# A transformer block in one kernel: the next chunk's projection behind two tiles of gate and up products, its rows turned one down tile later

**Profile.** The page is one execution under the profiler, slowest core; times in us unless marked ns, Lnnn a source line. Parts: engine busy times, 40 slices in busy tenths (PEclk is TensorE's granted clock), DMA queues, the critical chain, the costliest instruction groups (busy, mean ns, idle before and its releaser), DMA issues.

```text
span 1354.6 us, 28638 instructions
## 1 busy us (share of the span) xinstructions
PE 1246.3 (92%) x11348; PEld 600.5 (44%) x11348; DVE 1104.0 (82%) x1526; ACT 873.3 (64%) x1734; POOL 382.0 (28%) x464
## 2 busy tenths in 40 slices
PE   4999988999999999999998999999898989989897
PEld 2665633333333333333333333333355555555554
DVE  5688778989999998998998898896277787877876
ACT  2655567888888888888887887888542333424333
POOL 3000012222122231222212212212154454535544
PEclk7999989999999999999999999999899999999999
DMA  5798421322213333131221221210112223232211
GB/s 194 245 284 255 168 79 49 91 55 65 81 52 100 92 102 92 49 99 49 68 80 49 71 76 50 81 44 23 62 55 93 94 63 122 66 102 85 80 61 47
DMA packets 130293, 124.36 MB, mean 92 GB/s; under 512 B 47456, under 2 KB 101216, under 8 KB 130160
## 3 DMA queue, kind: packets, MB, share of 16 engines
q1 hardware_dynamic: 130160, 122.54, 30.3%
HBM read 71.04 MB, written 50.86 MB: 90 GB/s over the span
## 4 chain that ended last, share of the span: by engine, by line
PE 74%; DVE 12%; ACT 7%; issue 3%; DMA 2%; SPq 1%; POOL 0%; DVEq 0%; POOLq 0%; ACTq 0%
PE ps L1319 18%; PE ps L1384 12%; PE ps L1302 12%; DVE row_max L969 6%; PE ps L1222 6%; PE ps L1336 5%; PE ps L1205 5%; PE ps L1397 5%; ACT probs L838 4%; PE ps L1227 4%; PE ps L1249 2%; DMA q_stack<-max_rows 2%; PE ps L1295 2%; SPq L555 1%; PE ps L1369 1%
## 5 line engine op out<-in xcount | busy, mean ns | idle before, releaser
L969 DVE TENSOR_REDUCE row_max<-ps 128x2 f32<-128x1024 f32 (+1 forms) x512 | 567.0, 1152 | 42.3 <-PE ps L1227 25.7
L838 ACT ACTIVATE probs<-ps 128x512 f32<-128x512 f32 (+1 forms) x1024 | 506.9, 591 | 96.4 <-PE ps L1302 96.1
L707 POOL TENSOR_SCALAR_AFFINE_SELECT probs<-probs 128x512 f32<-128x512 f32 x256 | 162.1, 635 | 624.5 <-ACT probs L838 534.5
L1319 PE MATMUL ps<-probs,v_ones 128*32 128x512 f32 (+3 forms) x3072 | 328.7, 500 | 10.3 <-issue 8.9
L1302 PE MATMUL ps<-q_stack,k_stack 50*128 50x512 f16 (+1 forms) x1024 | 309.5, 370 | 15.2 <-DMA q_stack<-max_rows 10.4
L1222 PE MATMUL ps<-k_stack,q_stack 48*128 48x512 f16 (+3 forms) x1536 | 305.9, 329 | 11.3 <-DVE row_max L969 10.7
L872 ACT ACTIVATE silu<-ps 128x512 f32<-128x512 f32 x96 | 57.3, 597 | 216.5 <-PE ps L1384 216.5
L1302 PEld LDWEIGHTS ps<-q_stack,k_stack 50*128 50x128 f16 x1024 | 88.4, 93 | 210.9 <-ACT probs L838 174.6
L735 POOL TENSOR_TENSOR h_lo<-h_sb,h_hi 128x512 f16<-128x512 f32 x96 | 119.3, 1248 | 189.9 <-ACT h_hi L880 189.9
L1227 PE MATMUL ps<-above,one_of_half 64*128 64x64 bf16 (+1 forms) x2048 | 165.8, 203 | 0.0
L966 DVE TENSOR_REDUCE row_max<-ps 128x4 f32<-128x1024 f32 (+1 forms) x128 | 122.2, 955 | 34.0 <-PE ps L1227 33.2
(11 more groups left out here) (125 smaller groups left out, 1500.1 us busy)
## 6 DMA issues: line engine op xcount, KB each, us to landing
x_sb<-in_L_attn_x SPq DMA_DIRECT2D x32, 512.0 KB, 5.2
qk_parts<-parts SPq DMA_DIRECT2D x64, 256.0 KB, 3.4
attn_t<-o_sb SPq DMA_DIRECT2D x64, 256.0 KB, 2.7
q_stack<-qk_parts SPq DMA_DIRECT2D x192, 64.0 KB, 2.3
k_stack<-qk_parts SPq DMA_DIRECT2D x192, 64.0 KB, 2.3
v_rows<-v_sb SPq DMA_DIRECT2D x16, 512.0 KB, 3.2
v_flat<-v_rows SPq DMA_DIRECT2D x32, 256.0 KB, 3.3
v_sb<-attn_t SPq DMA_DIRECT2D x32, 256.0 KB
```

The costliest lines, as they stand in the source:

```text
L707: pool.affine_select(out=tile, in_=tile, compare_op=ALU.is_ge, fill=0.0, base=0, pattern=[[0, HG], [1, P]], channel_multiplier=-1).then_in ...
L838: act.activation(tile[:, j, 0:w], ps[:, 4 + use % 3, 0:w], ACT.Exp, scale=scale_of_batch).then_inc(exp_done, 1)
L969: dve.tensor_reduce(row_max[:, half, :, p, qt], banks[:, :, 0:w], AX.X, ALU.max).then_inc(s_free, 1)
L1319: last = pe.matmul(ps[32 * j:32 * j + 32, 7, c0:c0 + w * P], v_ones[n % 2][:, kt, j, :], probs[(NS * n + s) % RING][:, j, 0:w * P], start= ...
```

**Timings so far.**

- time before, median of 3 runs: 1362.4 us (1361.49 to 1367.6)
- the profiled execution: 1357.08 us, of which its span is 1354.6 us
- mean granted clock over the span: 0.978
- TensorE busy: 1246.3 us (92%)
- VectorE busy: 1104.0 us (82%)
- ScalarE busy: 873.3 us (64%)
- GpSimd busy: 382.0 us (28%)
- chain that ended last, by engine: PE 74%, DVE 12%, ACT 7%, issue 3%, DMA 2%, SPq 1%

**Task.**

```python
qkv = x @ W_qkv.T                       # 8192 x 768
attn = softmax(causal(q @ k.T / 4))     # 16 heads of 16, 1024 keys
x = layernorm(x + (attn @ v) @ W_proj.T)
wg, wu, wd = w_gate / 127, w_up / 127, w_down / 127
h = silu(x @ wg.T) * (x @ wu.T)         # 8192 x 768
x = layernorm(x + h @ wd.T)
```

**Change tried.** Four places change. On TensorE the projection of the next chunk comes behind two tiles of gate and up products, no longer behind one, and the high and low rows of the next chunk are turned ahead of down tiles 2 and 4, no longer 1 and 3. On VectorE `hidden` of tile 1 comes ahead of the two `y_bank`. On GpSimd the `inverse_deviation` of the first norm comes ahead of `h_lo` of tile 3, no longer of tile 2. The operations themselves and their number stay.

```diff
-        TURN_HI, TURN_LO = 1, 3
+        TURN_HI, TURN_LO = 2, 4
...
             def chunk_c(c, has_prev, has_next):
                 for hc in range(HC):
-                    if hc == 2 and has_next:
+                    if hc == 3 and has_next:
                         inverse_deviation(0, ln1_step, c + 1)
...
                 if has_prev:
                     z_banks(c - 1, i + par - 1, npar)
                 hidden(c, 0)
+                hidden(c, 1)
                 if has_next:
                     y_bank(n, ni, npar, 0)
                     y_bank(n, ni, npar, 1)
-                hidden(c, 1)
...
                 for hc in range(HC):
-                    if hc == 1 and has_next:
+                    if hc == 2 and has_next:
                         pe.wait_ge(z_done, 2 * c + 2)
                         project(c + 1)
```

**Forecast.** It took a loop through all four engines as the bound, TensorE's wait being slack. Laps of 23.96 us without slow stretches and the end chunks summed to +3.2 us, on 1362.4: 1365.6 us, range 1359 to 1375.

**After the run.** The kernel now needs 1.1% less time.

The change makes the kernel about 1% faster, a small gain but clear of the noise: 1347.2 us (median of 4, 1344.8 to 1351.7) against 1361.95, ratio 0.989 with a 95% interval of 0.985 to 0.993. The same kernel timed again beside other experiments gave 1353.1 us against 1360.5, 0.993 (0.990 to 0.996). I had predicted 1365.6 us, in a range of 1359 to 1375.

A forecast was written before the change was run, and what follows sets the result against it.

The forecast's parts named there:

- arc 1: Feed-forward loop from Z to X, through projection, statistics, rstd and first norm's apply: 14.04 us before, 14.81 forecast.
- Z: Moment VectorE has added the down product to both halves of z; Z to Z is one lap, forecast 23.96 us.
- X: End of ScalarE's x_hi_rows copy, where the loop's first part ends; forecast 14.81 us after Z, against 14.04.
- X comes 3.12 + 1.05 after that start: First norm's ln_apply, starting 0.03 us after rstd: 4.17 us from its start to the end of the x_hi_rows copy.
- the 5.3 us carried over: Excess of the earlier runs' median over the profiled execution, added to the forecast for the changed kernel.
- rstd is held back behind h_lo: GpSimd's queue: first norm's rstd waits for h_lo of tile 2, turning a 1.7 us gain into a 0.77 us loss.
- arc 2: Loop from X to the next Z through VectorE's queue, including the second norm's apply: 9.15 us, forecast unchanged.
- The slow stretches: Projections at 1.2 GHz costing 1.69 us each, six before (10.1 us); forecast took none after the change.
- Rival 1: Slow stretch moves to the wait before the high turn, in 8 of 13 laps: +5.2, 1370.8 us; chance 0.14.
- Rival 2: Slow stretches stay behind the projection or h wait, six at 1.69 us: +10.1, 1375.7 us; chance 0.12.
- Rival 3: GpSimd's rstd isn't held, var_eps alone releases it: lap 21.52 us, about 1331 us; chance 0.05.
- Rival 4: Projection wait might vanish, forecast 1.1 us; if extra slow stretches in timed executions end too, 1360.3 us; chance 0.11.

The follow-up runs named there:

- rstd at tile 4: The changed kernel with rstd of the first norm one h_lo later, behind that of tile 3: 1360.2 us, ratio 1.000.
- turns at 1 and 3: The changed kernel with the high and low turns ahead of down tiles 1 and 3 again: 1353.1 us, ratio 0.993.
- before with rstd at tile 3: The kernel before with only rstd of the first norm moved behind h_lo of tile 2: 1383.0 us, ratio 1.016.
- rstd at tile 2: The changed kernel with rstd of the first norm ahead of h_lo of tile 2 again: 1328.5 us, ratio 0.976.
- wait + 3: The changed kernel with three extra unused statistics instructions on VectorE behind the second norm's apply, lengthening TensorE's projection wait: 1367.1 us, ratio 1.003.

**Why the prediction was wrong.**

**What bounds the kernel** was right: a loop through four engines in which TensorE's wait is slack. That moving z ahead of the second norm's apply, alone, gave the 20.95 us of the one chunk without the wait shows it. (TensorE is through with the down products 2.45 us before z is begun by the earlier trace rows, 1116.74 - 1114.29, not 2.3; nothing hangs on it.)

**The steps of arc 1** held one by one up to the apply. From Z = 1072.10: projection to 3.77 (forecast 3.76), `y_bank` to 4.55 (4.55), var_eps to 7.02 (7.02), `hidden` to 7.6 (7.62), h_lo at 8.35 (8.34). The h_lo is in the chain above; the rest is in VectorE's timeline:

```profile
1075.90 0.75 DVE L1038 SCALAR_TENSOR_TENSOR x<-ps,v_scale,x_sb 128x512 f32<-128x512 f32 x1 [0.90 <-PE ps L1336]
1076.69 1.41 DVE L1045 BATCH_NORM_STATS2 stats<-x 128x6 f32<-128x256 f32 x4
...
1078.65 0.47 DVE L1056 TENSOR_SCALAR var_eps<-mean_var 128x4 f32<-128x4 f32 x1
1079.04 1.28 DVE L1115 SCALAR_TENSOR_TENSOR h_sb<-ps,silu 128x512 f32<-128x512 f32 x2
1082.61 2.21 DVE L1061 TENSOR_SCALAR x<-x,mean_var,rstd 128x256 f32<-128x256 f32 x4 [2.29 <-POOL rstd L692]
```

**The step that failed** is "X comes 3.12 + 1.05 after that start". The 3.12 us was the apply's length from the earlier trace rows (3.09 us, and 0.03 of hand-over) and was taken as its own cost. It was 1.39 us of work and 1.70 us of standing still beside two h_lo. Behind the later rstd only one h_lo is left beside it: 2.21 us. A second, small term is rstd's end, at Z+10.47 where I had 10.61: the hand-over of 0.10 us from the earlier trace rows was VectorE's var_eps coming late there, and behind h_lo alone there is none; 0.14 us less in all. Together 0.88 + 0.14 = 1.02 us a lap: 23.96 - 1.02 = 22.94. Fifteen first arcs by 1.02 are 15.3 us, and 3.2 - 15.3 = -12.1, which is the third stage's measured difference. These 15.3 us are also most of the 18.4 by which the median was missed; the other 3 lie outside the third stage, where of the 5.3 us carried over only 0.7 came, while the attention took 2.3 us longer. The mechanism I put in the middle, that rstd is held back behind h_lo, was right, 0.63 us (10.47 against 9.84) where I had 0.77; it was outweighed by a shorter apply.

The row that would have told me stood in the trace of the kernel before. The second norm's four applies take 3.40 us beside GpSimd's scaling of the attention output, and in the last but one chunk, which has no scaling, 1.38:

```profile
1328.77 1.38 DVE L1061 TENSOR_SCALAR z_sb<-z_sb,mean_var,rstd 128x256 f32<-128x256 f32 x4 [0.53 <-POOL rstd L692]
```

So some 2.0 of arc 2's 9.15 us are such standing still too; no run moves the scaling. I had even seen that var_eps ends with an h_lo, and not asked of the apply what I asked of var_eps.

**Arc 2** held: X to Z 9.15 us forecast, 1095.04 - 1085.90 = 9.14 measured. **The slow stretches**: none forecast, none measured in the laps, so the 10.1 us were right, but on a thin reason: I went by 7 of 13 waits of 1.97 us that had none, for a wait of 1.8 us that turned out to be 0.8. This part was in some measure luck. **Rival 1**, a slow stretch behind the high turn, did not come: none followed the 15 high turns behind 0.8 us here, nor those behind 1.6 and 1.7 us with rstd at tile 4, turns at 1 and 3, and before with rstd at tile 3. What the Trainium skill says of transposes (TensorE: Matmul & The Clock Gate, Part 4: PE-mode transpose) spoke for this rival, and in these kernels no slow stretch came of it. **Rival 2** did not come either. **Rival 3** was wrong for the change, whose rstd is held, but its sum was that of the kernel with rstd at tile 2: lap 21.52 worked out, 21.47 measured. **Rival 4** had the slack right at 1.1 us, but its time, 1360.3 us, did not come. Carrying the 5.3 us between profile and median over to the changed kernel was unsafe: the changed kernel's first median was 0.7 us above its profiled execution, and its two profiled executions differ by 6.6 us, nearly all of it ahead of the third stage.

**What to carry to other kernels.**

A duration read off a timeline is work plus whatever held the instruction; before it goes into a sum, look for the same instruction with other neighbours, and take min, median and max of its line. When an edit moves work on one engine, ask not only who waits for it but what it now runs beside. And in a loop through several engines, an idle wait on the busiest is slack: try each edit of a change alone, since here one of four, alone, took off more than all four together and another gave most of it back.

**What the runs showed of the hardware.**

VectorE's tensor_scalar on 128x256 fp32 in SBUF takes 0.40 us alone and up to 1.27 us when a GpSimd tensor_tensor of 1.16 us is running (rows of the kernel before); four in a row take 1.39, 2.21 or 3.09 us with none, one or two of them beside (rstd at tile 4, the change, the kernel before). In the kernel before and in the same with rstd at tile 3, TensorE's granted clock fell from 2.4 to 1.2 GHz behind 12 of 26 waits of 1.97 us, each time costing 1.69 us on the projection there. It did so behind one of 13 waits of up to 2.3 us (wait + 3), and behind no wait of 1.9 us or less in the laps of this stage, transposes behind them or not.
